# Running an RWKV recurrence over two neighbouring tiles per instruction: scan, product with r, carry and first columns in pairs

## The chip, the cores and the metric

The kernel runs on the eight cores of one Trainium2 chip. Each core takes one of eight batch entries (256 tokens of 512 channels) through the whole network; the cores do not talk to each other. The metric is the device time in microseconds of the slowest core.

## The reference

Four layers follow one another. Layers 0 and 2 of the reference are RWKV blocks of the same form, layer 1 is an attention block over latents with an MLP, layer 3 a small cross attention. The kernel's first RWKV block is called layer 0 in the code, its second one layer 1. What matters here is the recurrence of an RWKV block, cut from the reference:

```python
def step(s, rkvw):
    r_t, k_t, v_t, w_t = rkvw
    a = k_t[..., :, None] * v_t[..., None, :]
    out = jnp.einsum('bhi,bhij->bhj', r_t, u * a + s)
    s = a + w_t[..., :, None] * s
    return (s, out)
_, out = jax.lax.scan(step, s0, rkvw)
```

There are 32 heads, and each has a 16 by 16 state `s`. Each state entry decays by `w`, which belongs to its row, and takes in `k` times `v`. The output sums `r` times the state over the rows, with a bonus `u` on the newest term.

## The kernel before

**Tiles of the recurrence.** The 256 tokens are taken in two halves `h` of 128. The state has 16 columns, so a half is 16 tiles `g` (`NG = 16`), one for each column. A tile has 128 partitions by 512 elements: four groups `c` of 128 channels, each with 128 time steps. Along the 512 elements one `tensor_tensor_scan` on VectorE runs the recurrence; a zero in the decays at the first step of each group restarts it there, and the tile's first column holds the state the group starts from.

**The path of a tile.** SyncE loads values `v`, spread over the partitions, into one of 12 ring buffers (`load_v`, from line 389 on; `RING = 12`); the first three of a half 0 come straight from SBUF, the others through the DRAM tensor `v_rows`, which `store_v` fills. A buffer is loaded again when the four tiles of its group have been reduced. GpSimd multiplies by `k` and writes the first column (`drive`, lines 973 to 995): in half 0 a copy of the initial state (line 989) and a product (line 990), in half 1 a product (line 992) and the sum with the carried state (line 995). VectorE scans with the decays (`scan`, line 1191) and multiplies by `r` (`times_r`, line 1201). ScalarE takes the last column of half 0 as the carry (`carry_state`, line 871). TensorE sums groups of four tiles over the rows (`reduce_states`, line 617); after four groups the output of the half is whole.

**Where the operands lie.** Decays and `r` lie in PSUM: bank 3 holds the decays of half 0, bank 4 those of half 1, bank 5 holds `r_now`. ScalarE writes decays while it does `pd2` (lines 819 to 827): the rates, then a column of zeros, then the exponentials.

**What sets the order.** Each engine runs its instructions in the order in which they are issued, and four lists written out as text (`TENSOR_ORDER`, `VECTOR_ORDER`, `SCALAR_ORDER`, `GPSIMD_ORDER`) plus `SYNC_ORDER` say which job comes when, one string for each part of the network. A word names a job, a half and a piece: `scan0.5` is the scan of tile 5 in half 0, `rs0.5` its product with `r`, `kv0.5` GpSimd's part, `red1.2` the third reduction of half 1. The others that the text names: `f` mixes the shifted tokens, `xv`, `xk`, `xw`, `xr`, `xg` make the five mixed inputs, `pv`, `pk`, `pr`, `pg`, `pd1`, `pd2` are their projections, `r` the product of r and k for the bonus, `cf` the bonus, `rnow` the copy of `r` into PSUM. `o` reads the reduced output (line 1099), `sq`, `ot`, `oa`, `gn` normalise it, `wo` projects it, `n2`, `yt` and `y`, `yr` prepare the second mixing (lines 1075 and 1083 are its operations on VectorE), `fk`, `fr`, `fv` are the feed-forward part (`fr` is line 487, `fk` line 481 on TensorE). `guest` is a piece of the latent layer's work that fills gaps on TensorE.

Every job waits on semaphores for what it needs; a job that waits holds up all that follow it on its engine.

Of the kernel before, what the change touches and what calls it, by code (L numbers as in the profile page):

```python
# [1355 lines left out]
```

## Time and profile before

| | us |
|---|---|
| median of the two runs shown | 438.48 (436.93 and 440.02) |
| profiled execution, whole time | 416.24 |
| profiled execution, span from first to last instruction, slowest core | 414.1 |
| spans of the eight cores | 408.9 to 414.1 |
| TensorE matmuls busy | 369.6 (89%) |
| VectorE busy | 237.0 (57%) |
| ScalarE busy | 145.0 (35%) |
| GpSimd busy | 118.5 (29%) |

The spans come from one profiled execution, of which the slowest core was read. Busy shares are averages over the whole kernel; its stages differ, so the shares of a stretch say more than these. Two stretches hold the recurrences: from about 34 to 111 us that of layer 0, from about 299 to 367 us that of layer 1. Between them lies the latent attention with its MLP. In rows of a timeline the columns are: start in us, duration in us, engine, line of the kernel, operation, what it writes and reads, how many instructions were merged into the row, and in brackets the idle time before it with what ended that.

### The profile page before, as it was taken

The page shows a single profiled execution, that of the slowest core. Times are in us where ns is not written, and L with a number is a line of the kernel's source. Part 1 is how long each engine was busy: PE and PEld are TensorE (multiplying, and loading weights), DVE is VectorE, ACT ScalarE, POOL GpSimd, SP SyncE. Part 2 cuts the span into 40 slices and gives each one's busy share as a digit, 9 for nine tenths or more (in the row PEclk, how much of TensorE's full clock was granted, in tenths as well). Part 3 has the DMA queues.
Part 4 walks back from the last instruction along what each step waited for, and adds up shares of the span by engine and source line. Part 5 has one row for each costly group of instructions (what it writes and reads, how often), then busy time and mean ns, then how long its engine had stood idle before and what let it go on. Part 6 is the DMA issues. An engine that isn't in the chain of part 4 may idle for free.

```text
span 414.1 us, 6400 instructions; the slowest of 8 cores (408.9 to 414.1 us)
## 1 busy us (share of the span) xinstructions
PE 369.6 (89%) x2438; PEld 270.1 (65%) x2438; DVE 237.0 (57%) x434; ACT 145.0 (35%) x375; POOL 118.5 (29%) x171
## 2 busy tenths in 40 slices
PE   1899978599699999999899999999999789779995
PEld 0889866373447666666689876749997566237652
DVE  2468989989824111787511002016599999983512
ACT  2033252044242313897643013042424333063221
POOL 1007969807002020001010000000299898010000
PEclk9999999889889999999999999999999989887999
DMA  7967985699962363400002050866485656000001
GB/s 189 302 236 211 266 253 165 174 272 290 304 240 104 95 212 125 180 4 1 2 2 103 0 202 2 281 223 209 143 214 153 177 151 183 0 0 2 0 0 52
DMA packets 29870, 59.21 MB, mean 143 GB/s; under 512 B 2048, under 2 KB 2432, under 8 KB 29840
## 3 DMA queue, kind: packets, MB, share of 16 engines
q1 hardware_dynamic: 29840, 58.80, 46.7%
q8 instruction: 20, 0.33, 0.3%
q14 instruction: 10, 0.08, 0.1%
HBM read 54.60 MB, written 2.62 MB: 138 GB/s over the span
## 4 chain that ended last, share of the span: by engine, by line
PE 60%; DVE 16%; issue 8%; DMA 6%; POOL 5%; SPq 2%; ACT 1%; DVEq 0%; POOLq 0%; ACTq 0%
PE banks L487 13%; PE banks L481 13%; PE banks L691 7%; PE banks L703 7%; DVE region L1191 5%; DMA qT<-v_rows 3%; PE banks L638 3%; PE banks L664 3%; DVE region L1201 3%; PE banks L492 3%; PE banks L655 2%; POOL region L992 2%; PE banks L520 2%; SPq L404 1%; PE banks L680 1%
## 5 line engine op out<-in xcount | busy, mean ns | idle before, releaser
L481 PE MATMUL banks<-region,slot 128*128 128x128 f32 x640 | 77.1, 281 | 4.4 <-POOL region L971 2.8
L481 PEld LDWEIGHTS banks<-region,slot 128*128 128x128 f32 x640 | 75.2, 197 | 8.4 <-issue 8.1
L487 PE MATMUL banks<-slot,region 128*128 128x512 f32 x112 | 53.8, 631 | 2.6 <-DVE region L1111 2.6
L1191 DVE TENSOR_TENSOR_SCAN region<-banks,region 128x512 f32<-128x512 f32 x44 | 52.3, 1209 | 0.6 <-ACT banks L827 0.5
L487 PEld LDWEIGHTS banks<-slot,region 128*128 128x128 f32 x112 | 21.8, 202 | 28.2 <-issue 28.0
L965 POOL TENSOR_TENSOR lnbuf<-lnbuf,nhalf 128x1 f32<-128x1 f32 x8 | 4.4, 550 | 124.2 <-DVE lnbuf L1061 124.2
L1245 DVE CUSTOM_DVE_ANT_0 region<-banks,maskb 128x512 f32<-128x512 f32 x32 | 20.3, 685 | 21.8 <-PE banks L655 21.6
L992 POOL TENSOR_TENSOR region<-region 128x512 f32<-128x512 f32 x24 | 30.7, 1277 | 2.1 <-ACT region L814 1.5
L691 PEld LDWEIGHTS banks<-region,slot 128*128 128x128 f32 x256 | 29.3, 192 | 1.6 <-issue 1.6
L691 PE MATMUL banks<-region,slot 128*128 128x128 f32 x256 | 29.7, 275 | 0.0
L703 PE MATMUL banks<-slot,region 128*128 128x512 f32 x64 | 28.5, 592 | 0.0
L1201 DVE TENSOR_TENSOR region<-region,banks 128x512 f32<-128x512 f32 x44 | 28.3, 670 | 0.1
L990 POOL TENSOR_TENSOR region<-region 128x508 f32<-128x508 f32 x20 | 25.8, 1290 | 0.0
L492 PE MATMUL banks<-region,w2x 128*128 128x128 f32 (+1 forms) x192 | 24.4, 281 | 0.9 <-ACT region L816 0.5
L492 PEld LDWEIGHTS banks<-region,w2x 128*128 128x128 f32 (+1 forms) x192 | 22.0, 189 | 4.6 <-issue 2.5
L903 ACT ACTIVATE region<-region,lsmall 128x512 f32<-128x512 f32 x32 | 22.8, 717 | 5.4 <-DVE lsmall L1245 5.2
L1274 DVE TENSOR_TENSOR x<-xn,banks 128x512 f32<-128x512 f32 x2 | 1.4, 686 | 39.7 <-PE banks L703 39.7
L638 PE MATMUL banks<-ctxT,slot 128*128 128x256 f32 x96 | 23.6, 403 | 0.0
L638 PEld LDWEIGHTS banks<-ctxT,slot 128*128 128x128 f32 x96 | 19.2, 205 | 6.0 <-issue 3.3
L617 PE MATMUL banks<-region,small 128*32 128x512 f32 x88 | 13.5, 687 | 10.7 <-DVE region L1201 10.6
L1075 DVE TENSOR_TENSOR region<-region 128x256 f32<-128x256 f32 x16 | 7.8, 488 | 24.5 <-ACT region L764 24.5
L703 PEld LDWEIGHTS banks<-slot,region 128*128 128x128 f32 x64 | 11.9, 190 | 12.5 <-issue 12.4
(163 smaller groups left out, 577.7 us busy)
## 6 DMA issues: line engine op xcount, KB each, us to landing
region<-v_rows SPq DMA_DIRECT2D x41, 256.0 KB, 5.5
slot<-in_l_w SPq DMA_DIRECT2D x8, 1024.0 KB, 7.4
qT<-v_rows SPq DMA_DIRECT2D x9, 256.0 KB, 4.8
slot<-in_r_wv SPq DMA_DIRECT2D x2, 1024.0 KB, 11.4
slot<-in_r_wk SPq DMA_DIRECT2D x2, 1024.0 KB, 11.7
slot<-in_r_wr SPq DMA_DIRECT2D x2, 1024.0 KB, 13.7
slot<-in_r_wg SPq DMA_DIRECT2D x2, 1024.0 KB, 12.7
v_rows<-region SPq DMA_DIRECT2D x8, 256.0 KB, 4.1
```

The source lines that it names most:

```text
L481: i = pe.matmul(dst[:, o * P:(o + 1) * P], w[:, c, o * P:(o + 1) * P], v[:, c, :], start=(c == 0), stop=(c == NC - 1))
L487: i = pe.matmul(dst, v[:, c, :], w[:, c, :], start=(c == 0), stop=(c == NC - 1))
L492: i = pe.matmul(dst[:, o * P:(o + 1) * P], w2x[rows, field, o * P:(o + 1) * P], th[h][rows, tile, :], start=True, stop=True)
L638: k = pe.matmul(b[:, o * T:(o + 1) * T], w[:, c, (2 * piece + o) * P:(2 * piece + o + 1) * P], source[:, c, :], start=(c == 0), stop=(c == ...
L691: k = pe.matmul(b[:, o * P:(o + 1) * P], slots[W1_SLOTS[q]][:, c, o * P:(o + 1) * P], xnT[tt][:, c, :], start=(c == 0), stop=(c == NC - 1))
L703: k = pe.matmul(bank[3 + tt], hidden[tt][:, 4 * q + c, :], slots[W2_SLOTS[q]][:, c, :], start=(q == 0 and c == 0), stop=(q == 3 and c == 3))
L903: act.activation(v, v, ACT.Exp, bias=lsmall[:, 4 * (p % 2) + at:4 * (p % 2) + at + 1], scale=-1.0, accum_out=lsmall[:, 24 + h * NH + i:25 ...
L990: pool.tensor_tensor(tile[:, :, 1:P], tile[:, :, 1:P], kT[:, :, 0:P - 1], ALU.mult).then_inc(s["kv"], 1)
L992: pool.tensor_tensor(tile, tile, kT[:, :, P - 1:T - 1], ALU.mult).then_inc(s["kv_carry"], 1)
L1191: dve.tensor_tensor_scan(states, decays[h], states, 0.0, ALU.mult, ALU.add).then_inc(s["scanned"], 1)
L1201: dve.tensor_tensor(tile, tile, cm(r_now), ALU.mult).then_inc(s["rs"], 1)
L1245: dve.tensor_tensor_reduce(probs[p % 2][at], score_banks[at], maskb[:, :], -1.0 / DH, -MASKED, ALU.add, ALU.min, lsmall[:, k:k + 1]).then_ ...
```

## The change

Two neighbouring tiles become a pair `u` (8 pairs a half, `PR = 8`). The ring's 12 buffers now lie as six pairs, each 1024 elements in a row. One scan runs over both tiles of a pair, one product with `r` multiplies both (with `r_now` read twice), one copy on ScalarE takes both carries, and one GpSimd instruction writes both first columns. GpSimd still multiplies by `k` tile by tile, and the loads and the reductions stay tiles and groups of four. In half 0 the first columns are now written after the products, with a wait for these.

Since the scan reads decays for two tiles, these stand twice, in banks 3 and 4 together. So both halves use the same place: the decays of half 1 are written when the last scan of half 0 is done. The write leaves `pd2` and is a job of its own, `dec`. The initial states are laid out anew in DRAM and in SBUF so that two tiles' first columns can be copied at once, and the sum that centres them follows that layout.

All orders are rebuilt. Of the parts that the text speaks of, in the order lists, these lines are from before (-) and after (+):

```diff
 TENSOR_ORDER = (
-    "xt0 w1a0 w1b0 xv0 xw0 xk0 pv0 pk0 cv0 xr0 xt1 xg0 pd10 pd20 pr0 w1a1 w1b1 xv1 pg0 xk1 xw1 pv1 red0.0 cv1 pd11 "
-    "pd21 xr1 red0.1 cf0 xg1 pk1 pr1 red0.2 guest0.0 red0.3 pg1 red1.0 ot0 guest0.1 wo0 cf1 guest0.2 red1.1 yt0 "
-    "guest0.3 red1.2 fk0 red1.3 fr0 ot1 fv0 wo1 lxt0 lk0 yt1 lq0 fk1 fr1 fv1 lv0 lxt1 lq1 lk1 lv1 ",
+    "xt0 w1a0 xv0 w1b0 xk0 pv0 pk0 cv0 xw0 xr0 xg0 pd10 xt1 pd20 pr0 w1a1 xv1 xk1 w1b1 pg0 pv1 xw1 red0.0 cv1 xr1 "
+    "pd11 xg1 red0.1 pk1 cf0 pd21 pr1 red0.2 guest0.0 red0.3 pg1 ot0 red1.0 guest0.1 cf1 wo0 guest0.2 yt0 red1.1 "
+    "guest0.3 fk0 red1.2-3 fr0 ot1 fv0 wo1 lxt0 lk0 yt1 lq0 fk1 fr1 fv1 lv0 lxt1 lk1 lq1 lv1 ",
...
 VECTOR_ORDER = (
-    "m10 n10 f0 xv0 xk0 derive0 m11 xw0 n11 xr0 f1 xg0 scan0.0 r0 scan0.1 rs0.0 scan0.2 xv1 rs0.1 scan0.3 rs0.2 "
-    "scan0.4 xk1 rs0.3 pg0 xw1 scan0.5-7 rs0.4 scan0.8 rs0.5 scan0.9 rs0.6-7 scan0.10-11 rs0.8 cf0 scan0.12 xr1 xg1 "
-    "rs0.9 scan0.13 rs0.10 scan0.14 rs0.11 scan0.15 rs0.12-15 r1 scan1.0 rs1.0 scan1.1-2 o0 scan1.3 rs1.1 scan1.4 "
-    "rs1.2-3 scan1.5 rs1.4 scan1.6 oa0 rs1.5 gn0 scan1.7-8 rs1.6-8 pg1 scan1.9 wo0 cf1 scan1.10 n20 scan1.11 "
-    "rs1.9-11 y0 scan1.12-13 rs1.12 scan1.14-15 rs1.13-15 yr0 o1 oa1 gn1 fv0 wo1 n21 y1 yr1 fv1 ",
+    "m10 n10 f0 xv0 derive0 xk0 m11 n11 xw0 xr0 f1 xg0 scan0.0 xv1 r0 xk1 scan0.1 rs0.0 scan0.2 rs0.1 scan0.3 pg0 "
+    "xw1 rs0.2-3 scan0.4 xr1 scan0.5-6 xg1 rs0.4 scan0.7 rs0.5 cf0 rs0.6-7 scan1.0 r1 rs1.0 scan1.1 o0 rs1.1 oa0 "
+    "scan1.2 gn0 pg1 scan1.3-4 cf1 rs1.2-3 wo0 rs1.4 n20 scan1.5-6 y0 scan1.7 rs1.5-7 yr0 o1 oa1 gn1 fv0 wo1 n21 y1 "
+    "yr1 fv1 ",
...
+    "tc1.9 tc1.11 rcp1 tc1.13 tc1.15 scl1 res1 nrm1 madd0 m10 n10 f0 xv0 madd1 m11 xk0 xw0 n11 f1 xr0 xg0 r0 xv1 "
+    "xk1 scan0.0-1 xw1 rs0.0 pg0 rs0.1 scan0.2-3 xr1 scan0.4 rs0.2-3 scan0.5 rs0.4 scan0.6 rs0.5 xg1 scan0.7 rs0.6 "
+    "cf0 rs0.7 r1 scan1.0-1 o0 scan1.2 rs1.0-1 scan1.3-4 cf1 rs1.2 oa0 gn0 scan1.5 rs1.3-4 scan1.6 wo0 rs1.5 pg1 "
+    "n20 scan1.7 rs1.6-7 o1 y0 yr0 oa1 gn1 wo1 n21 y1 yr1 fv0 fv1 cs0 cs1 ca0 ca1 ",
 )
 SCALAR_ORDER = (
...
+    "xt0 w1a0 pv0 w1b0 pk0 cv0 pd10 xt1 pd20 dec0 w1a1 carry0.0 pr0 rnow0 pg0 w1b1 carry0.1 pv1 carry0.2-3 pd11 cv1 "
+    "carry0.4 pk1 carry0.5-6 gb0 pd21 dec1 pr1 carry0.7 pre0 rnow1 sq0 ot0 pg1 guest0.0 pre1 gb1 guest0.1 yt0 "
...
+    "pd20 pk0 pr0 dec0 rnow0 carry0.0-1 pg0 w1b1 carry0.2 pv1 carry0.3 gb0 cv1 carry0.4 pd11 carry0.5 pk1 "
+    "carry0.6-7 pd21 pr1 dec1 sq0 rnow1 guest0.8 pre0 guest0.9 ot0 pg1 gb1 pre1 guest0.10 yt0 sq1 ot1 guest0.11 fk0 "
...
 GPSIMD_ORDER = (
+    "pow10 pow11 kv0.0-2 xv1 kv0.3 xk1 kv0.4 xw1 kv0.5-7 xr1 xg1 kv1.0-5 pow20 kv1.6-7 pow21 lr0 lr1 ",
+    "vb0 rstd0 vb1 rstd1 pow10 pow11 kv0.0-1 xv1 kv0.2-3 xk1 kv0.4-5 xw1 kv0.6 xr1 kv0.7 xg1 kv1.0-7 pow20 pow21 ",
 )
```

In `SYNC_ORDER` layer 0 is as before; in layer 1 `st0` now stands ahead of the first two loads. The code that the words call:

```diff
-        decays = [bank[3], bank[4]]
+        decays = banks[:, 3:5, :].rearrange("p k n -> p (k n)")
...
+                def write_decays(layer, h):
+                    n = nth(layer, h)
+                    if n == 0:
+                        act.wait_ge(s["edge"], 2)
+                    else:
+                        act.wait_ge(s["scanned"], PR * n)
+                    if n == 2:
+                        act.wait_ge(s["l_new"], 2)
+                    act.wait_ge(s["ew"], up(n))
+                    twice = decays.rearrange("p (k c t) -> p k c t", k=2, c=NC)
+                    act.activation(twice[:, :, :, 0:1], zero_col.rearrange("p (k c t) -> p k c t", k=2, t=1), ACT.Copy)
...
+                    act.activation(twice[:, :, :, 1:P], rates[h][:, :, 0:P - 1].unsqueeze(1).broadcast_to([P, 2, NC, P - 1]), ACT.Exp, scale=-1.0)\
+                        .then_inc(s["decay"], 1)
...
-                def drive(layer, h, g):
+                def drive(layer, h, u):
...
+                    for k in range(2):
+                        i = NG * n + 2 * u + k
+                        pool.wait_ge(s[f"v_ring{i % RING}"], 16 * (i // RING + 1))
+                        if h == 0:
+                            pool.tensor_tensor(both[:, k, :, 1:P], both[:, k, :, 1:P], kT[:, :, 0:P - 1], ALU.mult).then_inc(s["kv_raw"], 1)
+                        else:
+                            pool.tensor_tensor(both[:, k], both[:, k], kT[:, :, P - 1:T - 1], ALU.mult).then_inc(s["kv_raw"], 1)
                     if h == 0:
...
+                        pool.wait_ge(s["kv_raw"], NG * n + 2 * u + 2)
+                        pool.tensor_copy(both[:, :, :, 0:1], s0[:, q:q + 2, :, jg:jg + 1]).then_inc(s["kv"], 1)
                     else:
...
+                        pool.tensor_tensor(both[:, :, :, 0:1], both[:, :, :, 0:1], carry[:, 2 * u:2 * u + 2, :].unsqueeze(3), ALU.add)\
+                            .then_inc(s["kv"], 1)
...
-                def scan(layer, h, g):
+                def scan(layer, h, u):
...
-                    dve.tensor_tensor_scan(states, decays[h], states, 0.0, ALU.mult, ALU.add).then_inc(s["scanned"], 1)
+                    both = pair_of(layer, h, u).rearrange("p k c t -> p (k c t)")
+                    dve.tensor_tensor_scan(both, decays, both, 0.0, ALU.mult, ALU.add).then_inc(s["scanned"], 1)
...
-                    dve.tensor_tensor(tile, tile, cm(r_now), ALU.mult).then_inc(s["rs"], 1)
+                    both = pair_of(layer, h, u).rearrange("p k c t -> p k (c t)")
+                    dve.tensor_tensor(both, both, r_now.unsqueeze(1).broadcast_to([P, 2, NC * P]), ALU.mult).then_inc(s["rs"], 1)
```

## Rows read from the trace of the kernel before

**Rows 1.** Stretches: busy us of PE, PEld, DVE, ACT, POOL; clock, DMA share, GB/s.

```profile
33.70:58.40 24.70, 22.84 (x194) 19.94 (x194) 21.44 (x26) 9.90 (x34) 19.59 (x26) 1.00 0.94 253
58.40:111.40 53.00, 41.93 (x237) 28.51 (x235) 51.12 (x73) 16.34 (x35) 31.41 (x46) 0.93 0.82 231
...
211.40:279.70 68.30, 68.30 (x378) 50.21 (x379) 6.12 (x14) 15.19 (x48) 2.33 (x4) 1.00 0.36 123
...
298.70:367.00 68.30, 60.60 (x384) 43.17 (x382) 67.45 (x89) 21.87 (x60) 51.31 (x72) 0.95 0.49 135
```

**Rows 2.** The chain of work that ended last, one piece: start, us, what.

```profile
41.59 14.13 DMA qT<-v_rows
```

**Rows 3.** Timeline of GpSimd in layer 0, first and second half.

```profile
55.77 0.19 POOL L989 COPY qT<-small 128x4 f32<-128x4 f32 x1 [3.53 <-DMA qT<-v_rows]
...
100.79 1.26 POOL L992 TENSOR_TENSOR region<-region 128x512 f32<-128x512 f32 x1
```

**Rows 4.** Timeline of VectorE around the late tile of layer 0.

```profile
53.96 1.22 DVE L1191 TENSOR_TENSOR_SCAN qT<-banks,qT 128x512 f32<-128x512 f32 x1
57.22 1.22 DVE L1191 TENSOR_TENSOR_SCAN qT<-banks,qT 128x512 f32<-128x512 f32 x1 [2.04 <-POOL qT L990]
```

**Rows 5.** Timeline of TensorE, second half of layer 0, and end of layer 1.

```profile
80.92 1.94 PE L617 MATMUL banks<-region,small 128*32 128x512 f32 x8 [4.53 <-DVE region L1201]
...
93.51 3.60 PE L487 MATMUL banks<-slot,ctxT 128*128 128x512 f32 x8
...
102.06 1.06 PE L617 MATMUL banks<-region,small 128*32 128x512 f32 x8
104.68 3.81 PE L481 MATMUL banks<-region,slot 128*128 128x128 f32 x32 [1.56 <-DVE region L1083]
111.44 1.94 PE L617 MATMUL banks<-region,small 128*32 128x512 f32 x8 [2.95 <-DVE region L1201]
113.30 5.79 PE L487 MATMUL banks<-slot,region 128*128 128x512 f32 x8
...
372.63 5.81 PE L481 MATMUL banks<-region,slot 128*128 128x128 f32 x32
```

**Rows 6.** Timeline of VectorE, instructions that follow each other without a gap.

```profile
67.87 2.45 DVE L1201 TENSOR_TENSOR region<-region,banks 128x512 f32<-128x512 f32 x4
...
314.57 1.10 DVE L1132 SCALAR_TENSOR_TENSOR region<-banks,small,region 128x128 f32<-128x128 f32 x4
315.59 0.68 DVE L1201 TENSOR_TENSOR region<-region,banks 128x512 f32<-128x512 f32 x1
316.18 3.45 DVE L1191 TENSOR_TENSOR_SCAN region<-banks,region 128x512 f32<-128x512 f32 x3
319.55 0.66 DVE L1201 TENSOR_TENSOR region<-region,banks 128x512 f32<-128x512 f32 x1
```

**Rows 7.** Timeline of VectorE towards the end of layer 0.

```profile
86.28 0.69 DVE L1109 TENSOR_TENSOR region<-region 128x512 f32<-128x512 f32 x1 [1.48 <-ACT region L835]
...
100.36 0.42 DVE L1075 TENSOR_TENSOR region<-region 128x256 f32<-128x256 f32 x1
100.81 1.66 DVE L1083 SCALAR_TENSOR_TENSOR region<-region,small 128x128 f32<-128x128 f32 x2
102.39 1.49 DVE L1075 TENSOR_TENSOR region<-region 128x256 f32<-128x256 f32 x1
103.92 0.61 DVE L1083 SCALAR_TENSOR_TENSOR region<-region,small 128x128 f32<-128x128 f32 x2
```

**Rows 8.** Timeline of ScalarE, the decays of half 0 in layer 0.

```profile
32.76 0.20 ACT L823 ACTIVATE banks<-region 128x4 f32<-128x4 f32 x1
...
33.03 0.58 ACT L827 ACTIVATE banks<-region 128x508 f32<-128x508 f32 x1
```

**Rows 9.** Timeline of ScalarE, layer 1, reading out r.

```profile
300.01 0.60 ACT L829 ACTIVATE region<-banks 128x512 f32<-128x512 f32 x1
```

**Rows 10.** Timeline of VectorE, the first scans of layer 1.

```profile
298.60 2.57 DVE L1191 TENSOR_TENSOR_SCAN xT<-banks,xT 128x512 f32<-128x512 f32 x2 [3.92 <-POOL xT L990]
```

More of the change, by code:

```diff
@@ L70 @@
 RING = 12
+PR = NG // 2
 DIRECT = 3
@@ L98 @@
 TENSOR_ORDER = (
[10 rows of a table removed]
[10 rows of a table added]
 )
 VECTOR_ORDER = (
[13 rows of a table removed]
[10 rows of a table added]
 )
 SCALAR_ORDER = (
[11 rows of a table removed]
[10 rows of a table added]
 )
 GPSIMD_ORDER = (
-    "pow10 pow11 kv0.0-5 xv1 kv0.6-7 xk1 kv0.8 xw1 kv0.9-14 xr1 xg1 kv0.15 kv1.0-10 pow20 kv1.11-15 lr0 pow21 lr1 ",
-    "vb0 rstd0 vb1 rstd1 pow10 pow11 kv0.0-4 xv1 kv0.5-8 xk1 kv0.9-11 xw1 kv0.12-13 xr1 kv0.14-15 kv1.0-7 xg1 "
-    "kv1.8-14 pow20 kv1.15 pow21 ",
+    "pow10 pow11 kv0.0-2 xv1 kv0.3 xk1 kv0.4 xw1 kv0.5-7 xr1 xg1 kv1.0-5 pow20 kv1.6-7 pow21 lr0 lr1 ",
+    "vb0 rstd0 vb1 rstd1 pow10 pow11 kv0.0-1 xv1 kv0.2-3 xk1 kv0.4-5 xw1 kv0.6 xr1 kv0.7 xg1 kv1.0-7 pow20 pow21 ",
 )
@@ L214, in program @@
                  "mixed1", "decay", "ruk", "g_tanh", "kv",
-                 "kv_carry", "scanned", "carried", "carry_scaled", "v_kept", "r_now", "rs", "reduced", "o_read", "squared", "relu", "g_scaled", "scaled_o", "v_stored",
+                 "kv_raw", "scanned", "carried", "carry_scaled", "v_kept", "r_now", "rs", "reduced", "o_read", "squared", "relu", "g_scaled", "scaled_o", "v_stored",
                  "inv_dev", "gn_scaled", "gated", "x_new", "edge", "s0_in")
@@ L289, in program @@
         gated_o, dev, gate, key_in = ((cm(part(NC * P)), second) for second in (m[3], ruk, m[2], m[1]))
-        ring = [cm(part(NC * P)) for _ in range(8)] + [v[:, 2 * i:2 * i + 2, :].rearrange("p c (k t) -> p (c k) t", k=TT)
-                                                        for v in (xT, qT) for i in range(2)]
+        pairs = [part(2 * NC * P) for _ in range(4)] + [v.rearrange("p c t -> p (c t)") for v in (xT, qT)]
+        ring = [cm(v[:, i * NC * P:(i + 1) * NC * P]) for v in pairs for i in range(2)]
+        pairs = [v.rearrange("p (k c t) -> p k c t", k=2, c=NC) for v in pairs]
         v_before = [part(NC * P) for _ in range(TT)]
@@ L296, in program @@
         last_decay = part(NC)
-        zero_col = part(NC)
+        zero_col = part(2 * NC)
         late = [part(NC * P) for _ in range(4)]
@@ L337, in dense_bank, with pair_of @@
             return bank[HOME[layer, j, h, i]]
+        def pair_of(layer, h, u):
+            return pairs[(PR * nth(layer, h) + u) % (RING // 2)]
         def span(h, by=0):
@@ L614, in reduce_states @@
                             pe.wait_ge(s["l_o_read"], 4)
[L615 removed]
+                    pe.wait_ge(s["rs"], PR * n + 2 * jg + 2)
                     for q in range(4):
@@ L866, in dense, with carry_state @@
                         act.activation(cpT, d[:, 0:T].rearrange("p (k q) -> p k q", k=TT), ACT.Copy).then_inc(s["c_pt"], 1)
-                def carry_state(layer, g):
-                    act.wait_ge(s["scanned"], NG * nth(layer, 0) + g + 1)
-                    act.activation(carry[:, g, :].unsqueeze(2), ring[(NG * nth(layer, 0) + g) % RING][:, :, P - 1:P], ACT.Copy).then_inc(s["carried"], 1)
+                def carry_state(layer, u):
+                    act.wait_ge(s["scanned"], PR * nth(layer, 0) + u + 1)
+                    act.activation(carry[:, 2 * u:2 * u + 2, :].unsqueeze(3), pair_of(layer, 0, u)[:, :, :, P - 1:P], ACT.Copy)\
+                        .then_inc(s["carried"], 1)
+                def write_decays(layer, h):
[10 more added lines that the diff above has]
+                    if h == 0:
+                        act.activation(last_decay.unsqueeze(2), rates[0][:, :, P - 1:P], ACT.Exp, scale=-1.0)
+                    act.activation(twice[:, :, :, 1:P], rates[h][:, :, 0:P - 1].unsqueeze(1).broadcast_to([P, 2, NC, P - 1]), ACT.Exp, scale=-1.0)\
+                        .then_inc(s["decay"], 1)
                 def next_r(layer, h):
@@ L951, in run @@
                             next_r(layer, h)
+                        elif j == "dec":
+                            write_decays(layer, h)
                         elif j == "carry":
@@ L971, in add_x @@
                     pool.tensor_tensor(v, v, ext[:, :, span(h, 1)], ALU.add).then_inc(s["mixed1"], 1)
-                def drive(layer, h, g):
-                    n, q, jg = nth(layer, h), g % 4, g // 4
-                    i = NG * nth(layer, h) + g
-                    tile = ring[i % RING]
+                def drive(layer, h, u):
+                    n, q, jg = nth(layer, h), 2 * (u % 2), u // 2
+                    both = pair_of(layer, h, u)
                     if h == 1 and q == 0:
-                        pool.wait_ge(s["carried"], NG * layer + g + 4)
+                        pool.wait_ge(s["carried"], PR * layer + u + 2)
@@ L986, in drive @@
                     if h == 0:
[L987 removed]
+                        if u == 0:
                             pool.wait_ge(s["ready"], 1)
[L989 to L993 removed]
+                        pool.wait_ge(s["kv_raw"], NG * n + 2 * u + 2)
```

51 lines of the change are left out of this document (19 added, 32 removed), and 41 rows, old and new, of tables (SCALAR_ORDER, TENSOR_ORDER, VECTOR_ORDER).

## The prediction

> **What bounds the kernel now.** I read the busy time by stretch first [rows 1]. From 211 to 280 us TensorE is busy all of the time; no edit here removes a matmul, so nothing is to be had there. The change works in two other stretches, the recurrence of layer 0 (33.7 to 111.4 us) and that of layer 1 (298.7 to 367 us). In layer 1 VectorE is busy for 67.45 of 68.3 us, in the later part of layer 0 for 51.12 of 53.0, in the earlier part for 21.44 of 24.7. So the end of each recurrence is set by how much VectorE has to do and in what order. Second, the chain of waits in layer 0 [rows 2]: its longest piece is the load of tile 11 into the ring, 14.13 us from issue at 41.59, landing at 55.72. GpSimd and VectorE then wait for that one tile [rows 3, 4]: a gap of 3.53 us on the one and 2.04 us on the other. It is the one place where DMA sets the pace, and in the change the SyncE order of layer 0 stays as it was. Third, TensorE at the end of layer 0 [rows 5]: it waits 2.95 us for the last product with r, and the eight reductions that follow take 1.94 us where eight alike took 1.06 at 102.06; the eight matmuls of fr0 take 5.79 us where eight alike took 3.60 at 93.51. The granted clock dropped there, and what follows is TensorE's work up to the latent stage, so time saved before fr0 is kept.
>
> **The change, part by part.**
>
> *64 scans become 32, 64 products with r become 32.* Three scans in a row take 3.45 us and the next instruction starts 3.37 after the first, 1.12 each; four products take 2.45, one alone 0.66, so a step of 0.597 each [rows 6]. What of that is fixed per instruction? The trace has no scan of another length. Four operations of 128 elements take 1.02 to the next start (from 314.57 to 315.59, 0.255 each), so 384 elements more cost 0.34 us, 0.89 ns each, and a product of 1024 would take 0.60 + 0.45 = 1.05 instead of 1.19: 0.14 saved. The other end is nothing saved, twice the time. One operation of 256 elements takes 0.42 us [rows 7] and one of 512 takes 0.66 to 0.69 [rows 6]: 0.94 to 1.05 ns an element, by which the step of 0.597 holds 0.06 to 0.12 that is fixed. I take 0.06 for either kind, the low end of this last, whose sizes are the nearest: 32 x 2 x 0.06 = 3.8 us over both layers, ends 0 and 9.
>
> Here the Trainium skill (Perfetto Trace Analysis, Optimizing Scalar/DVE Operations) gives an overhead of some 125 ns for a VectorE operation on PSUM; scan and product both read PSUM, and by it the saving would be 8.0 us. That is near the upper end of what the rows allow, and no row here shows it.
>
> *Pairs wait for their second tile.* In layer 0 this bites at tile 11. Tile 10 was scanned at 53.96 while 11 was awaited [rows 4]; now the pair starts when 11 is multiplied: 55.77 + 1.26 for the product, then the first column behind a wait, some 0.3, makes it 57.4 [rows 3], against 57.22: +0.2, and it scans two tiles, +1.06. Work moved into the gap pays back: xr1, four operations, stands ahead of this scan now, -1.0 [rows 6]. The next pair needs 2 x 1.26 + 0.2 on GpSimd and is there at 60.1, half a microsecond after VectorE asks: +0.5.
>
> *Start of layer 0.* f1 and xg0 stand ahead of scan0.0, and xt1, for which f1 waits, now comes behind xw0, xr0, xg0 and pd10 on TensorE; I estimate scan0.0 at about 36 us instead of 33.7. By tile 11 five scans (2.18), four products (1.13) and some 5 us of mixing must be done: 36 + 10.9 + 4.5 + 5 = 56.4, still ahead of 57.4. So the late start costs nothing, and the 0.06s saved before tile 11 bring nothing either. Without the stall as cover it would cost 2 us less some 0.5.
>
> *Decays stand twice, in one pair of banks for both halves.* Writing them took 0.20 + 0.58 us [rows 8]; two copies take at most 0.2 + 1.2, four times in the kernel, on an engine that is busy at most 40% of these stretches [rows 1]. New is that the second half's decays can be written only once scan0.7 is done, 1.4 to 1.6 us later with the hand-over. VectorE has work for that time: in layer 0 rs0.5, cf0 and rs0.6-7 (4.0 us), in layer 1 rs0.6, cf0, rs0.7, r1 (3.5 us). In layer 1 ScalarE has pd21 and pr1 (an estimated 1.8) behind carry0.7 ahead of the write, together 3.4: just covered. What queues behind it on ScalarE is sq0, r_now and the guests, none wanted within 4 us. I put it at 0; with no cover it is 1.5 in layer 0 and 3.4 in layer 1.
>
> *Carry and first columns.* GpSimd issues 16 fewer short operations per layer, 0.2 each, and waits once per pair for its own products. It has slack in both stretches (31.41 of 53 us, 51.31 of 68.3 [rows 1]); 0.
>
> *The rest of layer 0.* After tile 11 ten pair scans and twelve pair products remain: 22 x 0.06 = -1.3. The gap of 1.48 us at gn0 [rows 7] came from ot0, which stood behind red1.0 on TensorE, and that waited 4.53 us for rs1.3 [rows 5]. Now ot0 stands ahead of red1.0: sq0, ot0 and the two activations take an estimated 4 us, and rs1.1, oa0 and scan1.2 cover 3.9: -1.5. Then y0: at 100.81 two operations took 1.66 us that take 0.61 at 103.92, and at 102.39 one took 1.49 that took 0.42 at 100.36 [rows 7], while GpSimd was at the last tiles' products [rows 3]. These operations read SBUF alone. Now only kv1.7 is left by then, so y0 is half clear: -1.0 (ends 0 and -2.1). Sum for VectorE: 0.2 + 1.06 - 1.0 + 0.5 - 1.3 - 1.5 - 1.0 = -3.0 us, ends -4.2 and 0.
>
> *TensorE at the end of layer 0.* fk0 now stands ahead of red1.2. While fk0 runs (3.8 us), VectorE needs scan1.7 and rs1.5-7, 5.6 us, so with red1.2 between, TensorE waits some 0.8 us before red1.3 and not 2.95. The nearest row is fk0 at 104.68: 1.56 us idle before it, and its 32 matmuls still took 3.81 [rows 5], the full clock. So I take 1.06 and 3.60 for red1.3 and fr0: -0.9 - 2.2 = -3.0 rounded, ends 0 and -3.0.
>
> *Layer 1.* The decays of half 0 and r0 both stand behind pr0 now, and r0, xv1, xk1 ahead of the first scan. pr0 leaves ScalarE at 300.01 + 0.60 [rows 9], the three operations take 1.8, so scan0.0 starts at 302.5; before it started at 298.60 after 3.92 us of idling [rows 10]. The 1.8 us are work that came later before: net +1.8 to 2.1. Against it 31 x 0.06 = -1.9 for what follows. Sum 0. The low clock of the last fk0 (5.81 us, [rows 5]; 3.81 at full clock) I leave: before it o1, sq1 and y0 still follow the last product one by one. Ends -3 (clock stays up) and +3.4 (decays exposed).
>
> *Latent stage.* Its orders are reshuffled around the same work, on a TensorE with hardly a gap; 0, ends -2 and +2.
>
> **Sum.** -3.0 - 3.0 + 0 + 0 = -6 us on the profiled execution: span 414.1 to 408, time 416.24 (2.1 lie around the span) to 410.1, a ratio of 0.985. The median of the two runs shown, 438.48, is 5.3% above the profiled execution of the same program; I scale the ratio to it: 432.0.
>
> **Rivals.**
>
> *A, the saving drowns.* The 0.06s are real, yet layer 0 keeps its gap at gn0, the slow y0 and the low clock: VectorE 0.2 + 1.06 - 1.0 + 0.5 - 1.3 = -0.5, the rest 0. Span 413.5, time 437.9. For it: in layer 0 the first half hangs on one DMA, in layer 1 the late start eats the gain. Against: the moved ot0 is a plain order on TensorE. Chance 0.22.
>
> *B, the clock holds at both ends.* To the -6 come -3 from the last fk0 and ot1 and -1 from a clear y0: -10, span 404.1, 427.7. Speaks for it that the wait before the last red1.3 shrinks there too. Chance 0.20.
>
> *C, the coarse grain, slower than before.* Every hand-over from VectorE that falls behind a scan comes on average half a scan more late, 0.55 us. There are about ten on each layer's path (xv1, xk1, pg0, xr1, xg1, cf0, o0, oa0, wo0, y0). If all are on the path, 20 x 0.55 = +11 against -6: span 419, 443.8. It decides from eleven of the twenty on. Against: VectorE's own order is the bound, and most consumers have slack. Chance 0.13. The Trainium skill has this rule in the same section as above: where VectorE causes gaps on other engines, splitting operations may finish work sooner.
>
> The forecast has 0.45. **Range.** The ends of the terms give -12 to +4 us, 424.7 to 442.8 at the level of the two runs; that is the forecast's own range. As one program is shown at 416 and at 437 to 440, a time of the new one at the lower level, near 410, holds about a quarter, so the range goes from 408 to 442. About 2% can be told from no change here, 8.3 us on the span. Beyond it lie B and a part of the forecast, 0.28; C beyond +2% has 0.06; the rest 0.66.
>
> **What would show it.** Scans of 1024 at 2.2 us and products at 1.13 to 1.2. Scan0.5 near 57.4 after a short gap. The last product of layer 0 near 108 instead of 111.4, red1.3 near 1.06 and fr0 near 3.6 us. In layer 1 the first scan near 302.5 and a gap below 0.5 us ahead of scan1.0. I am wrong if scan1.0 waits for decays by over a microsecond, if fr0 still takes over 5 us, or if stretches from 111 to 298 us move by more than 2.

## The result and the profile after

| | median, us | ratio to before | 95% interval |
|---|---|---|---|
| before | 436.93 (11 runs) | | |
| changed | 417.96 (12 runs) | 1.0075 | 1.0053 to 1.0096 |

The change makes the kernel 0.75% slower; the forecast was 1.5% faster. The two medians are not comparable, as in part of the executions some cores were granted a lower TensorE clock; the ratio is taken between undisturbed executions (the lowest of before took 414.38), and where the text below gives a time "on the undisturbed cores", it is the mean span, over all executions of a run, of the cores that were granted 0.96 of the clock or more (413.5 us for the changed kernel).

The profiled execution took 416.85 us, its span on the slowest core was 414.8, eight cores between 411.3 and 414.8. On the page, the groups of instructions (line, engine, operation | busy time, mean ns of one | idle time before, and what ended it):

```profile
L481 PE MATMUL banks<-region,slot 128*128 128x128 f32 x640 | 78.5, 284 | 5.2 <-DVE region L1151 5.2
...
L1210 DVE TENSOR_TENSOR_SCAN region<-banks,region 128x1024 f32<-128x1024 f32 x22 | 49.8, 2274 | 0.9 <-POOL region L1011 0.9
...
L1220 DVE TENSOR_TENSOR region<-region,banks 128x1024 f32<-128x1024 f32 x22 | 25.9, 1201 | 0.0
```

Scan and product do what was asked of them and hardly wait. The new thing is in the first line: TensorE's dense jobs wait 5.2 us for line 1151 of VectorE, which mixes the tokens. Nearly all of it is one wait, at the start of layer 0. TensorE there:

```profile
31.51 1.16 PE L492 MATMUL banks<-region,w2x 64*128 64x128 f32 x8
37.27 6.17 PE L481 MATMUL banks<-region,slot 128*128 128x128 f32 x32 [4.60 <-DVE region L1151]
```

And VectorE in the same stretch:

```profile
33.57 1.61 DVE L1102 SCALAR_TENSOR_TENSOR region<-region,small 128x128 f32<-128x128 f32 x2
...
35.56 0.62 DVE L1102 SCALAR_TENSOR_TENSOR region<-region,small 128x128 f32<-128x128 f32 x2
36.09 1.12 DVE L1151 SCALAR_TENSOR_TENSOR region<-banks,small,region 128x128 f32<-128x128 f32 x4
...
38.48 2.28 DVE L1210 TENSOR_TENSOR_SCAN region<-banks,region 128x1024 f32<-128x1024 f32 x1
46.04 0.69 DVE L1155 TENSOR_TENSOR region<-banks,region 128x512 f32<-128x512 f32 x1 [5.28 <-PE banks L492]
46.65 0.68 DVE L1202 TENSOR_TENSOR region<-region 128x512 f32<-128x512 f32 x1
...
63.33 2.28 DVE L1210 TENSOR_TENSOR_SCAN qT<-banks,qT 128x1024 f32<-128x1024 f32 x1
65.53 2.26 DVE L1210 TENSOR_TENSOR_SCAN region<-banks,region 128x1024 f32<-128x1024 f32 x1
```

pr0 (line 481 at 37.27) starts as xg0 (line 1151 at 36.09) ends, and takes 6.17 us where the same 32 matmuls took 3.84 before, without a wait:

```profile
31.64 3.84 PE L481 MATMUL banks<-region,slot 128*128 128x128 f32 x32
```

The granted clock is 0.60 from 37.20 to 43.50 us in the changed kernel, and 1.00 from 31.60 to 35.50 us in before. Behind pr0 the second tile half's mixing (line 1155) comes late, so VectorE idles 5.28 us, and scan0.5 starts at 63.33, with no gap ahead of it. Busy time by stretch, which answers to [rows 1]:

```profile
33.70:58.40 24.70, 20.58 (x154) 19.05 (x155) 19.35 (x22) 5.01 (x15) 15.54 (x17) 0.86 0.62 174
58.40:111.40 53.00, 45.22 (x267) 31.06 (x267) 51.87 (x50) 20.56 (x49) 34.91 (x41) 0.97 0.87 236
...
298.70:367.00 68.30, 58.78 (x390) 44.20 (x389) 64.43 (x56) 19.96 (x51) 51.77 (x58) 0.95 0.49 129
```

The columns are length, TensorE, its weight loads, VectorE, ScalarE, GpSimd, granted clock, DMA share, GB/s. In the first stretch VectorE does 2.1 us less than before, and the clock was granted at 0.86 instead of in full.

Where the two kernels part company is best seen from four points, each a mean over the eight cores of the profiled execution (first scan's start and last product's end in either layer; the tail is the mean span less the last of them):

| us | before | after | after less before |
|---|---|---|---|
| layer 0, first scan | 33.9 | 38.1 | +4.2 |
| layer 0, last product | 110.1 | 113.5 | +3.4 |
| from there to the first scan of layer 1 | 185.9 | 189.6 | +3.7 |
| layer 1, first scan to last product | 70.1 | 65.7 | -4.5 |
| tail | 44.9 | 44.2 | -0.8 |

The differences are taken before rounding. The last four add up to +1.9 us on a mean span of 411.1, half a per cent in this one execution of either.

### The profile page after: what moved, and what is told of

Read it like the earlier page. It is cut to its first block, busy times and chain, and to the rows that moved or that the text cites. A ratio compares the mean times of both kernels' runs of the same rounds, so it can differ in the third digit from the quotient of the medians.

```text
span 414.8 us, 6262 instructions; the slowest of 8 cores (411.3 to 414.8 us)
## 1 busy us (share of the span) xinstructions
PE 368.4 (89%) x2438; PEld 271.9 (66%) x2438; DVE 236.8 (57%) x370; ACT 142.9 (34%) x359; POOL 116.0 (28%) x139
## 4 chain that ended last, share of the span: by engine, by line
PE 61%; DVE 24%; issue 7%; DMA 4%; ACT 2%; POOL 1%; SPq 0%; DVEq 0%; ACTq 0%; POOLq 0%
PE banks L481 14%; PE banks L487 12%; DVE region L1210 7%; PE banks L691 7%; PE banks L703 7%; PE banks L638 3%; PE banks L492 3%; PE banks L664 3%; DVE region L1220 3%; PE banks L520 2%; DVE qT L1210 2%; DMA region<-v_rows 2%; PE banks L655 2%; PE banks L680 2%; PE banks L475 1%
## 5 line engine op out<-in xcount | busy, mean ns | idle before, releaser
L481 PE MATMUL banks<-region,slot 128*128 128x128 f32 x640 | 78.5, 284 | 5.2 <-DVE region L1151 5.2
L481 PEld LDWEIGHTS banks<-region,slot 128*128 128x128 f32 x640 | 76.5, 199 | 9.4 <-DVE region L1151 5.6
L487 PE MATMUL banks<-slot,region 128*128 128x512 f32 x112 | 51.7, 611 | 3.9 <-DVE region L1130 3.5
L1210 DVE TENSOR_TENSOR_SCAN region<-banks,region 128x1024 f32<-128x1024 f32 x22 | 49.8, 2274 | 0.9 <-POOL region L1011 0.9
L1002 POOL TENSOR_TENSOR region<-region 128x512 f32<-128x512 f32 x24 | 31.7, 1339 | 9.1 <-DMA region<-v_rows 9.1
L691 PEld LDWEIGHTS banks<-region,slot 128*128 128x128 f32 x256 | 29.4, 192 | 1.7 <-issue 1.4
L691 PE MATMUL banks<-region,slot 128*128 128x128 f32 x256 | 29.7, 275 | 0.0
L703 PE MATMUL banks<-slot,region 128*128 128x512 f32 x64 | 28.5, 592 | 0.0
L492 PE MATMUL banks<-region,w2x 128*128 128x128 f32 (+1 forms) x192 | 26.3, 289 | 2.1 <-ACT region L800 1.1
L492 PEld LDWEIGHTS banks<-region,w2x 128*128 128x128 f32 (+1 forms) x192 | 23.6, 197 | 5.6 <-issue 5.0
L1220 DVE TENSOR_TENSOR region<-region,banks 128x1024 f32<-128x1024 f32 x22 | 25.9, 1201 | 0.0
L1155 DVE TENSOR_TENSOR region<-banks,region 128x512 f32<-128x512 f32 x12 | 8.1, 684 | 23.7 <-PE banks L492 23.7
```

Source lines behind the costliest of these rows:

```text
L481: i = pe.matmul(dst[:, o * P:(o + 1) * P], w[:, c, o * P:(o + 1) * P], v[:, c, :], start=(c == 0), stop=(c == NC - 1))
L487: i = pe.matmul(dst, v[:, c, :], w[:, c, :], start=(c == 0), stop=(c == NC - 1))
L492: i = pe.matmul(dst[:, o * P:(o + 1) * P], w2x[rows, field, o * P:(o + 1) * P], th[h][rows, tile, :], start=True, stop=True)
L691: k = pe.matmul(b[:, o * P:(o + 1) * P], slots[W1_SLOTS[q]][:, c, o * P:(o + 1) * P], xnT[tt][:, c, :], start=(c == 0), stop=(c == NC - 1))
L703: k = pe.matmul(bank[3 + tt], hidden[tt][:, 4 * q + c, :], slots[W2_SLOTS[q]][:, c, :], start=(q == 0 and c == 0), stop=(q == 3 and c == 3))
L1002: pool.tensor_tensor(both[:, k], both[:, k], kT[:, :, P - 1:T - 1], ALU.mult).then_inc(s["kv_raw"], 1)
```

## The experiments

The theory that came out of the traces has two parts. First, PSUM banks: the planner `plan()` hands the four banks of the dense jobs round in TensorE's order, and a job waits until the job that had its bank before has been read. In before, pr0 gets bank 2 after xt1; in the rebuilt order it gets bank 2 after xg0. On VectorE xg0 stands behind f1, and f1 waits for xt1, which was moved back. So TensorE waits for a VectorE instruction on which pr0 doesn't depend by its data. Second, in layer 1 cv0 and pd10 now stand ahead of xt1 on ScalarE, and the table load for the gate, which in before ran at 276.73 us while ScalarE had nothing else to do, behind pv0; on VectorE r0 and two mixings stand ahead of the first scan. The rival to both is that the grain of two tiles itself costs what was lost (C of the prediction).

**All orders as before, pairs kept.** The lists of before, two words of `scan`, `rs`, `kv` and `carry` drawn into one; `dec0` behind `pd20`, `dec1` behind `carry0.7`. The words on VectorE, for instance:

```diff
-"m10 n10 f0 xv0 derive0 xk0 m11 n11 xw0 xr0 f1 xg0 scan0.0 xv1 r0 xk1 scan0.1 rs0.0 ...
+"m10 n10 f0 xv0 xk0 derive0 m11 xw0 n11 xr0 f1 xg0 r0 scan0.0 xv1 rs0.0 scan0.1 xk1 rs0.1 ...
```

> The pairs of the change, with the orders of the kernel before: each scan, product, carry and first column stands where its second tile stood, the decays of half 0 stand right behind pd2, those of half 1 right behind the last carry. Theory (the orders cost the time, the pairs save it): pr0 of layer 0 gets its bank from xt1 and starts near 31.6 us as before, the first scan of layer 1 starts near 300, scans step 2.20 us and products 1.12; time 1 to 4 us below before, ratio 0.990 to 0.998. Rival (the grain costs the time: hand-overs wait for scans twice as long): as slow as the change, ratio 1.005 to 1.01, with both starts early and the loss inside the recurrences.

Measured: ratio 0.9953, 0.9865 to 1.0041. The grain does not make the kernel slower than before; whether it gains in these orders is unclear by the ratio, as the interval holds 1. On the undisturbed cores it takes 409.0 us against 410.6 of before. Mean last product of layer 0: 110.3 (before 110.1), of layer 1: 363.5 (366.1). pr0 starts at 32.58 on the slowest core and takes 3.84.

**One word on VectorE.** The changed kernel, xg0 ahead of f1 in layer 0:

```diff
-xw0 xr0 f1 xg0 scan0.0 xv1
+xw0 xr0 xg0 f1 scan0.0 xv1
```

> The changed kernel with one swap on VectorE in layer 0: xg0 ahead of f1. Theory (pr0's bank is xg0's, and xg0 stood behind f1): TensorE's gap of 4.60 us ahead of pr0 goes, pr0 starts near 32.6 and takes 3.8 at the full clock instead of 6.2, xv1 comes to VectorE near 40 instead of 46.0, its gap of 5.28 us shrinks below 2, the last product of layer 0 ends 3 to 6 us earlier than 114.8; time 412 to 415, ratio 0.994 to 1.001. Rival (that gap is covered by the late tile 11 or by the grain): the recurrence ends within 1 us of 114.8, ratio 1.005 to 1.01.

Measured: ratio 0.9919, 0.9882 to 0.9957; 0.0156 less than the changed kernel's. On the undisturbed cores it takes 408.3 us against 413.5 on the earlier occasion. TensorE and then VectorE on its slowest core:

```profile
33.73 3.84 PE L481 MATMUL banks<-region,slot 128*128 128x128 f32 x32
```

```profile
40.92 0.69 DVE L1155 TENSOR_TENSOR region<-banks,region 128x512 f32<-128x512 f32 x1 [0.79 <-PE banks L492]
41.52 1.78 DVE L1202 TENSOR_TENSOR region<-region 128x512 f32<-128x512 f32 x1
...
107.19 3.46 DVE L1220 TENSOR_TENSOR region<-region,banks 128x1024 f32<-128x1024 f32 x3
```

No wait ahead of pr0, the full clock, 0.79 us of idling where it was 5.28. The mean last product of layer 0 comes at 108.4 instead of 113.5, though nothing but the place of one job changed. xg0 still frees the bank; it only no longer stands behind f1.

**The bank alone, with single tiles.** The kernel before, xt1 moved behind xg0 and pd10 as the change has it, nothing else; so pr0 gets xg0's bank here too.

```diff
-cv0 xr0 xt1 xg0 pd10 pd20 pr0        # TensorE
+cv0 xr0 xg0 pd10 xt1 pd20 pr0
-cv0 xt1 pd10 pd20 pr0                # ScalarE
+cv0 pd10 xt1 pd20 pr0
```

It was run on two occasions, on a second chip. Single tiles in the new orders, xt1 early and the second run of both starts ran there too; times from there are compared only with those of the same occasion.

> The kernel before, single tiles, with one edit: xt1 of layer 0 behind xg0 and pd10 on TensorE, behind pd10 on ScalarE, so that pr0 gets xg0's bank as in the change. Theory (bank order, whatever the tile size): pr0 starts near 36 us instead of 31.6 and with low clock, VectorE gets r and xv1 5 us later; the late tile 11 takes back 2 us, so 2 to 5 us slower than before, ratio 1.004 to 1.012. Rival (only the pairs suffer from it): within 1 us of before, 0.998 to 1.002.

> The kernel before, its single tiles kept, with one thing of the new orders: in layer 0 the transpose job xt1 stands behind xg0 and pd10 on TensorE and behind pd10 on ScalarE, so that pr0 takes the PSUM bank of xg0 instead of xt1's. Theory (the bank is what the change lost at the start of layer 0, whatever the tiles are): TensorE waits 4 to 5.5 us ahead of pr0, released by VectorE, pr0 takes over 5 us instead of 3.84, and the whole is 2 to 5 us slower than before (ratio 1.004 to 1.012). Rival (the pair of tiles is what made the start late, and the wait is only its shadow): no wait ahead of pr0 beyond 1 us, ratio 0.998 to 1.002.

Measured: medians of 443.11 against 441.72 us, and 442.02 against 441.54; neither gave a ratio. On the undisturbed cores, of which there were only three and two, it takes 414.7 us against 410.1 of before, and 416.2 against 409.9. The trace shows where. TensorE on core 6 of the second:

```profile
29.96 1.16 PE L492 MATMUL banks<-region,w2x 64*128 64x128 f32 x8
36.16 5.75 PE L481 MATMUL banks<-region,slot 128*128 128x128 f32 x32 [5.05 <-DVE region L1132]
```

VectorE on the same core:

```profile
34.99 1.11 DVE L1132 SCALAR_TENSOR_TENSOR region<-banks,small,region 128x128 f32<-128x128 f32 x4
36.14 0.69 DVE L1140 TENSOR_TENSOR region<-region 128x512 f32<-128x512 f32 x1
36.75 1.22 DVE L1191 TENSOR_TENSOR_SCAN region<-banks,region 128x512 f32<-128x512 f32 x1
42.58 0.69 DVE L1183 TENSOR_TENSOR region<-region 128x512 f32<-128x512 f32 x1 [4.61 <-ACT region L829]
```

The same wait, the same slow pr0 and a gap on VectorE, without a single pair in the kernel; on the eight cores the wait is 5.04 to 5.07 us and pr0 takes 5.33 to 5.93. The mean last product of layer 0 came at 116.1 us, where before has 110.1 on the first chip. Part of these 6 us can be the clock, granted at 0.80 or 0.81 in that stretch on six of the cores; on the other two, at 0.91, the last product came at 115.7 and 118.5. So the loss at the start of layer 0 belongs to the order and the bank, not to the pairs.

**Layer 1's start put back.**

```diff
-pd10 cv0 xt1 xr0 pd20 xg0                       # TensorE
+pd10 xt1 cv0 xr0 xg0 pd20
-w1a0 pv0 pree0 w1b0 cv0 pd10 xt1 w1a1           # ScalarE
+w1a0 pree0 w1b0 pv0 xt1 pd10 cv0 w1a1
-pd20 pk0 pr0 dec0 rnow0
+pd20 dec0 pk0 pr0 rnow0
-xg0 r0 xv1 xk1 scan0.0-1 xw1                    # VectorE
+xg0 scan0.0 r0 xv1 scan0.1 xk1 xw1
```

> The changed kernel with the start of layer 1 as in the kernel before: the table load back ahead of w1b0, xt1 ahead of cv0 on ScalarE and TensorE, the decays ahead of pk0, the first scan ahead of r0, xv1, xk1. Theory: first scan near 300 instead of 304.5, the last product of layer 1 2 to 4 us earlier than 370.2, time 414 to 416, ratio 0.998 to 1.003. Rival (VectorE is bound by its sum of work after that and merely does the same later): less than 1 us.

Measured: ratio 0.9970, 0.9931 to 1.0010; 0.0105 under the changed kernel's. On the undisturbed cores it takes 411.6 us against 413.5. VectorE:

```profile
301.24 2.29 DVE L1210 TENSOR_TENSOR_SCAN xT<-banks,xT 128x1024 f32<-128x1024 f32 x1 [5.28 <-POOL xT L1007]
...
305.53 2.29 DVE L1210 TENSOR_TENSOR_SCAN qT<-banks,qT 128x1024 f32<-128x1024 f32 x1 [0.82 <-POOL qT L1007]
```

The way from layer 0's last product to this first scan takes 185.3 us (mean), as before, and 4.3 less than in the changed kernel. Not all of it is kept: first scan to last product now takes 68.2 instead of 65.7, as the second scan waits for GpSimd. Net -1.8, which is what the undisturbed cores show (-1.9); the ratios, taken on two occasions, make more of it.

**Both.**

> Both of the last two edits. Theory: the gains add, as the stretch between the layers is TensorE's; 5 to 9 us below the change, time 409 to 413, ratio 0.983 to 0.995. Rival (grain): no better than 1.0.

> The kernel of pairs with both starts mended (xg0 ahead of f1 on VectorE in layer 0; xt1 ahead of cv0, the table load and w1b0 ahead of pv0 and the first scan ahead of r0 in layer 1), beside the single tiles with the same orders. Theory (start of layer 0 and start of layer 1 are two separate losses that add): ratio to before 0.981 to 0.989. Rival (one of the two only moves the wait on): 0.992 to 0.997.

Measured: 0.9853 (0.9819 to 0.9887), and on the other chip 0.9847 (0.9801 to 0.9894). On the undisturbed cores it takes 405.9 us against 410.6 of before, and 406.3 against 409.9. This version, called the mended kernel below, beats both kernels; at 409.88 us median on the first chip it is 1.5% faster than before. The two single gains, 0.0156 and 0.0105, give 0.026, and 0.022 came: they add within the intervals. TensorE, then VectorE, on its slowest core:

```profile
109.89 3.67 PE L487 MATMUL banks<-slot,region 128*128 128x512 f32 x8
```

```profile
105.23 3.46 DVE L1220 TENSOR_TENSOR region<-region,banks 128x1024 f32<-128x1024 f32 x3
...
293.82 2.29 DVE L1210 TENSOR_TENSOR_SCAN xT<-banks,xT 128x1024 f32<-128x1024 f32 x1 [5.28 <-POOL xT L1007]
296.02 1.26 DVE L1202 TENSOR_TENSOR region<-region 128x512 f32<-128x512 f32 x1
```

**Single tiles in these orders.** The kernel before with the last version's lists, each pair's word written as two; the decays stay in `pd2`, as in before.

```diff
-xr0 xg0 f1 scan0.0 xv1 r0 xk1 scan0.1 rs0.0
+xr0 xg0 f1 scan0.0 scan0.1 xv1 r0 xk1 scan0.2 scan0.3 rs0.0 rs0.1
```

> The kernel before, single tiles, in the orders of e4_both, each word for a pair replaced by the words of its two tiles. This tells what pairing is worth under one order. Theory (0.12 us a pair saved, 3.8 us in all, grain of little weight): 2 to 4 us slower than e4_both, ratio 0.990 to 0.996. Rival (grain costs more than the fixed parts): as fast as e4_both or faster, 0.985 or less.

> The kernel before, one tile a scan, with the orders of the kernel of pairs and both starts mended, each pair's jobs written as two. Theory (pairs save 22 x 0.05 us a scan and as much a product, and spare overhead at the seams): 2 to 4 us slower than the kernel of pairs with the same orders, ratio to before 0.990 to 0.998. Rival (all the gain of the mended kernel is its orders): within 1 us of it.

Measured: 1.0089 (1.0031 to 1.0148) and 1.0111 (1.0038 to 1.0185). On the second occasion the pairs in the same orders stood at 0.9847. How much of the difference is the pairs' is read from its parts. By the means of the two traces, first scan to last product takes 73.1 against 71.7 us in layer 0 and 70.7 against 68.2 in layer 1: 4.0 us before rounding, against the 3.8 by which the pairs' instructions are shorter. The way between the layers is alike (208.6 and 208.0). The tail, 50.1 against 46.0, goes with the clock: on cores granted 0.95 or more there it takes 43.4 to 45.1 us in either kernel, on those granted 0.79 to 0.81 it takes 51.2 to 53.8, and of the latter the single tiles had six cores and the pairs two. On the undisturbed cores the single tiles take 409.2 and 410.7 us beside 410.1 and 409.9 of before, and the pairs 406.3 on the second occasion. So the pairs save about 4 us here, and the new orders by themselves gain or lose nothing that can be told; that single tiles are slower in them than in before's, as the ratios have it, is not shown. The rival that all of the gain lies in the orders falls.

**xt1 early again, with and without one load more.** First the mended kernel with xt1 ahead of xg0, so that pr0 has xt1's bank once more:

```diff
-cv0 xw0 xr0 xg0 pd10 xt1 pd20 pr0               # TensorE
+cv0 xw0 xr0 xt1 xg0 pd10 pd20 pr0
-cv0 pd10 xt1 pd20 dec0                          # ScalarE
+cv0 xt1 pd10 pd20 dec0
-xr0 xg0 f1 scan0.0                              # VectorE
+xr0 f1 xg0 scan0.0
```

> As e4_both, but pr0 is freed the other way: xt1 ahead of xg0 on TensorE and ahead of pd10 on ScalarE, f1 ahead of xg0 on VectorE again. Theory: pr0 as early, f1 and w1a1 some 2 us earlier than in e4_both, scan0.0 near 35.5, scan0.1 near 41; until tile 11 lands that is worth 1 us at most: ratio 0.980 to 0.986. Rival (the gain came from xg0's place, not from the bank): back to 0.995 or worse.

Measured: a median of 441.39 us and no ratio; 406.7 us on the undisturbed cores, against 410.1 of before. So the rival, back to 0.995 or worse, falls. Then with the load of one more tile ahead of the weights on SyncE's queue:

```diff
-ld0.2-10 w0.0 w0.2 ld0.11-15
+ld0.2-11 w0.0 w0.2 ld0.12-15
```

> As e6_xt1_early, with the load of tile 11 ahead of the two weight loads on SyncE. If tile 11 holds up the recurrence once the start is early, scan0.5 starts 1 to 3 us earlier and the last product of layer 0 too: ratio 0.975 to 0.984. If not, VectorE is bound by its work alone: within 1 us of e6_xt1_early.

> The mended kernel of pairs with xt1 of layer 0 ahead of xg0 again on TensorE and ScalarE, and one more tile load ahead of the first weights on SyncE's queue. Theory (with the bank put right, the place of xt1 does not matter much): within 2 us of the mended kernel, ratio to before 0.980 to 0.990, the last product of layer 0 ends within 1.5 us of 108.7. Rival (the bank was only half, and the lateness of xt1 the other half): 2 to 4 us faster than the mended kernel.

Measured: 0.9907 (0.9813 to 1.0001), and no ratio on the second occasion, at a median of 438.74 beside 441.02 of the mended kernel. On the undisturbed cores it takes 406.3 and 406.1 us, beside 406.7 without the extra load and 406.3 of the mended kernel: no difference that can be told, and not the 2 to 4 us of the rival. Ahead of scan0.5 VectorE has no gap on any core, with the extra load or without, so tile 11 does not hold up the recurrence here. The mean last product of layer 0 comes at 108.9 us against 108.3 on the same occasion. TensorE on core 6:

```profile
33.48 3.84 PE L481 MATMUL banks<-region,slot 128*128 128x128 f32 x32
```

On VectorE xg0 stands behind f1 here, as in the changed kernel, and pr0 doesn't wait: its bank is xt1's. There are thus two cures, another bank or an earlier release of the same one, and they are worth the same in layer 0.

## Why the prediction was wrong

**The step that failed: "So the late start costs nothing."** It followed xt1 to f1 and xg0 on VectorE and put scan0.0 at 36 us (the mean was 38.1). It did not ask which PSUM bank each dense job gets once TensorE's list is rebuilt. Pr0 waited 4.60 us, ran at a granted clock of 0.60, and pushed back w1a1, xv1 and the scans: scan0.5 started at 63.33, not 57.4, and without a gap ahead of it on any core, so the stall at tile 11 that was to absorb the lateness was gone. Layer 0's last product came at 113.5 (mean) where -3.0 had been forecast from 110.1. With the wait gone it comes at 108.4 [one word on VectorE], -1.7, although the first scan still starts 2.8 us late, at 36.7: scan0.5 then starts at 57.6 (mean), close to the forecast. The swap is worth 5.1 us at this product, 5.2 on the undisturbed cores and 6.5 by the ratios; layer 0's sum was off by 6.4 (-3.0 forecast, +3.4 came).

**Second, layer 1's first scan.** "scan0.0 starts at 302.5": it started at 304.50. The term counted r0, xv1 and xk1 on VectorE and let pr0 stand where it was. (The times of the two traces can be compared here: the matmuls of pv0 start at 282.25 us in before and at 282.15 after.) But ScalarE:

```profile
286.58 1.28 ACT L940 ACT_TABLE_LOAD   x1
...
290.18 1.50 ACT L764 ACTIVATE region<-banks,small 128x128 f32<-128x128 f32 x4
...
301.69 0.60 ACT L822 ACTIVATE region<-banks 128x512 f32<-128x512 f32 x1 [2.98 <-PE banks L481]
```

Behind pv0, the table load, cv0 and pd10, xt1's copy (line 764) starts at 290.18 instead of 288.18, VectorE mixes its tokens later, and TensorE waits for that ahead of w1a1 and pr0:

```profile
293.30 1.13 PE L520 MATMUL banks<-region,w1x 128*128 128x128 f32 x8 [1.37 <-DVE region L1102]
```

So pr0's copy starts at 301.69 instead of 300.01 [rows 9]. VectorE:

```profile
302.33 1.05 DVE L1202 TENSOR_TENSOR region<-region 128x512 f32<-128x512 f32 x1 [5.64 <-ACT region L822]
303.30 1.28 DVE L1155 TENSOR_TENSOR region<-banks,region 128x512 f32<-128x512 f32 x2
304.50 2.27 DVE L1210 TENSOR_TENSOR_SCAN xT<-banks,xT 128x1024 f32<-128x1024 f32 x1
```

Of the 2.0 us too late, pr0 is 1.7; r0 at 1.05 instead of 0.68 is the rest. Undoing the whole of the late start, the forecast part too, gave 1.8 us.

**What the instructions cost was right.** Scans start 2.20 us apart (63.33 and 65.53 above), against 1.123 for one tile [rows 6]: 0.05 saved a pair. Three products in a row go on 1.12 each (111.41 below), against 2 x 0.597: 0.07. With 32 of either that is 3.8 us, the sum taken. The per-instruction cost of the Trainium skill (Perfetto Trace Analysis, Optimizing Scalar/DVE Operations), 125 ns, would have made it 8.0; the trace bears out less than half of that.

**The end of layer 0 on TensorE came as forecast on the slowest core, but half as large on the mean of the cores; y0 came clear.** VectorE:

```profile
107.26 0.39 DVE L1094 TENSOR_TENSOR region<-region 128x256 f32<-128x256 f32 x1
107.69 0.62 DVE L1102 SCALAR_TENSOR_TENSOR region<-region,small 128x128 f32<-128x128 f32 x2
108.22 0.42 DVE L1094 TENSOR_TENSOR region<-region 128x256 f32<-128x256 f32 x1
108.68 0.61 DVE L1102 SCALAR_TENSOR_TENSOR region<-region,small 128x128 f32<-128x128 f32 x2
...
111.41 3.45 DVE L1220 TENSOR_TENSOR region<-region,banks 128x1024 f32<-128x1024 f32 x3
```

TensorE:

```profile
109.79 3.73 PE L481 MATMUL banks<-region,slot 128*128 128x128 f32 x32
113.46 1.06 PE L617 MATMUL banks<-region,small 128*32 128x512 f32 x8
114.92 1.06 PE L617 MATMUL banks<-region,small 128*32 128x512 f32 x8 [0.40 <-DVE region L1220]
116.06 3.67 PE L487 MATMUL banks<-slot,region 128*128 128x512 f32 x8
```

The last reductions take 1.06, fr0 3.67 at full clock, the wait is 0.40 (0.8 forecast). Before they took 1.94, 5.79 and 2.95 [rows 5]: 3.0 us of the lateness is given back, so that fr0 ends at 119.7, only 0.6 later than before. But the term was read off the slowest core of before. There the wait is 2.94 or 2.95 us on all eight cores, yet fr0 takes 3.67 us on two of them and 4.91 to 5.79 on six; by the means, the way from the last product to the end of fr0 went from 6.4 us to 4.9, 1.5 less and not 3.0. Nor was the moved fk0 needed for it: with pairs in before's orders the wait is 0.74 us (mean; 2.73 on one core), and fr0 takes 3.67 on all cores. y0 is clear, 2.04 us for its four rows instead of 4.18 [rows 7], the far end of that term.

**The gap at gn0** went away as forecast, but the three rows that stand there took longer:

```profile
84.97 1.03 DVE L1123 TENSOR_TENSOR region<-region 128x512 f32<-128x512 f32 x1
...
88.12 1.13 DVE L1128 TENSOR_TENSOR region<-region 128x512 f32<-128x512 f32 x1
89.28 1.81 DVE L1130 TENSOR_TENSOR region<-region 128x512 f32<-128x512 f32 x1
```

3.97 us where three at 0.69 would take 2.07: 1.9 against the 1.5 gained. The 0.92 us ahead of scan1.0 of layer 0 were GpSimd's, which had waited 3.94 us for a load: VectorE starts at 77.03, and the decays' write had ended at 73.28.

**Decays and latent stage** cost nothing, as said. The exponentials of half 1 in layer 1, on ScalarE:

```profile
333.82 1.04 ACT L880 ACTIVATE banks<-region 128x1016 f32<-128x1016 f32 x1
```

They end at 334.86; the first scan that reads them starts at 335.80, right behind another instruction of VectorE. From the end of fr0 to xt1's copy in layer 1 the kernel with layer 1's start put back takes 168.5 us (mean), before took 169.1: nothing was lost in the latent stage between.

**Rivals.** C had the right sign and, at 1.012, the nearest ratio (by the profiled span, 414.8, A's 413.5 is nearer), but by the wrong cause: pairs in before's orders are not slower, and in the mended orders they are about 4 us faster than single tiles. The rule on splitting that stood beside it, from the Trainium skill (Perfetto Trace Analysis, Optimizing Scalar/DVE Operations), is for a VectorE that is not saturated. In layer 1 VectorE is busy for 64.43 of 68.3 us, so that rule does not bear here. A falls too: the gap at gn0, the slow y0 and the low clock at fr0, in which the saving was to drown, all went; a wait that no rival named took more. With the bank alone put right, the mean span is 407.5 us, 3.6 below before's and not 6. The end of fr0 comes 3.2 us earlier there: VectorE's sum in layer 0 is 1.3 short of its forecast, behind scan0.5, and the TensorE term 1.5; the late pr0 of layer 1 is made up for behind it, where the tail is 1.5 shorter. With both starts mended the ratio is 0.985, the one forecast, but there layer 1 starts early, which the forecast did not have, so that agreement is in part luck. That the median of 417.96 lies in the range of 408 to 442 speaks for no term of the sum: the terms alone gave 424.7 to 442.8.

## What to carry to other kernels

When a list of jobs is rebuilt, work out anew which buffer each job inherits and who frees it: a job can come to wait for an instruction that it has nothing to do with. Look at the releaser in brackets at the first wait that is new, and ask whether it is data or a buffer. Before a low clock goes into a sum, look for it on every core: the one at fr0, read off the slowest, was missing on two of the eight. A change whose instructions save what was costed can still lose by one word in an order; undoing the order piece by piece, with the change kept, shows it.
